# First attention: the low halves of a weight chunk one turn behind its high halves, and another order within a turn

**Profile.** One profiled execution on the slowest core, in us unless ns is written; L12 is line 12 of the kernel. 1 busy time (PEld: TensorE's weight loads), 2 busy tenths in 40 slices (PEclk: granted clock), 3 DMA queues, 4 the chain that ended last, 5 costly groups with the idle time before them and its releaser, 6 DMA issues.

```text
span 665.1 us, 13163 instructions
## 1 busy us (share of the span) xinstructions
PE 542.5 (82%) x3993; PEld 369.6 (56%) x3993; DVE 421.1 (63%) x1168; ACT 316.5 (48%) x751; POOL 125.6 (19%) x155
## 2 busy tenths in 40 slices
PE   6777568876299999999999479999898629999990
PEld 5655444443166666666666347676676326665660
DVE  3565545555067768878788556888885256774454
ACT  1444335445068755455555214565555207883220
POOL 4010020000560000000056510111110027202440
PEclk9767755559589999999999855999997759999995
DMA  8643334355764444535356381333342035620116
GB/s 239 207 142 118 141 110 138 133 160 182 252 156 151 143 134 126 170 97 150 137 180 217 111 219 70 93 95 96 112 132 75 16 127 148 189 96 26 64 65 181
DMA packets 35933, 89.77 MB, mean 135 GB/s; under 512 B 4584, under 2 KB 23472, under 8 KB 35840
## 3 DMA queue, kind: packets, MB, share of 16 engines
q1 hardware_dynamic: 31840, 77.94, 37.2%
q0 software_dynamic: 4032, 11.02, 5.7%
HBM read 68.10 MB, written 22.38 MB: 136 GB/s over the span
## 4 chain that ended last, share of the span: by engine, by line
PE 61%; DVE 20%; issue 6%; DMA 5%; ACT 4%; POOL 2%; SPq 1%; DVEq 0%; POOLq 0%; ACTq 0%
PE bank L771 25%; PE bank L794 11%; DVE region L1521 6%; PE bank L782 4%; PE bank L671 2%; PE bank L918 2%; DMA region<-normal_rows,gi 2%; PE bank L846 2%; PE bank L612 2%; PE bank L740 1%; PE bank L892 1%; DMA keys<-region 1%; PE bank L874 1%; DVE wlo L1225 1%; PE bank L694 1%
## 5 line engine op out<-in xcount | busy, mean ns | idle before, releaser
L771 PE MATMUL bank<-whi,region 128*128 x504 | 172.2, 384 | 0.1
L1225 DVE SCALAR_TENSOR_TENSOR wlo<-stage,whi 128x768 f16<-128x768 f32 x96 | 91.4, 958 | 39.4 <-ACT whi L966 38.9
L1086 ACT ACTIVATE sg<-bank 128x256 f32<-128x256 f32 x126 | 48.4, 384 | 103.7 <-PE bank L771 103.2
L771 PE MATMUL bank<-wlo,region 128*128 x252 | 96.8, 384 | 0.0
L1417 DVE SCALAR_TENSOR_TENSOR hh<-bank,sg 128x256 f32<-128x256 f32 x126 | 53.2, 422 | 59.2 <-ACT sg L1086 53.9
L525 POOL DMA_INDIRECT token_results<-region,si x42 | 47.9, 1140 | 209.2 <-DVE region L1431 208.0
L966 ACT ACTIVATE whi<-stage 128x768 f16<-128x768 f32 x96 | 80.6, 848 | 0.0
L1138 ACT ACTIVATE region<-bank 125x336 f32<-125x336 f32 x128 | 55.0, 455 | 46.0 <-PE bank L903 44.3
L771 PEld LDWEIGHTS bank<-whi,region 128*128 128x128 f16 x504 | 49.8, 99 | 48.4 <-issue 3.0
L1521 DVE TENSOR_REDUCE region<-bank 112x1 f32<-112x375 f32 x128 | 65.1, 538 | 9.9 <-PE bank L892 9.2
L794 PE MATMUL bank<-whi,hThi 128*128 x252 | 68.8, 273 | 1.1 <-DVE hTlo L1423 0.8
(11 more groups left out here) (234 smaller groups left out, 860.6 us busy)
## 6 DMA issues: line engine op xcount, KB each, us to landing
stage<-in_wst SPq DMA_DIRECT2D x48, 768.0 KB, 4.1
values<-region SPq DMA_DIRECT2D x8, 750.0 KB
wlo<-keys SPq DMA_DIRECT2D x8, 750.0 KB, 11.3
region<-values SPq DMA_DIRECT2D x8, 750.0 KB
keys<-region SPq DMA_DIRECT2D x24, 187.5 KB
whi<-token_results SPq DMA_DIRECT2D x16, 224.0 KB, 5.6
normal_rows<-xn SPq DMA_DIRECT2D x2, 896.0 KB, 6.3
normal_rows<-xn SPq DMA_DIRECT2D x8, 224.0 KB, 3.1
```

Of the source, the lines that this page charges most:

```text
L771: last = pe.matmul(pb[par][:, :], st[:, s, k, :], mvg[:, w, ds(off + k * 2 * FC, 2 * FC)], start=(n == 0), stop=(n == 3 * KD - 1))
L1086: nc.scalar.activation(sg[:, par, :], pb[par][:, 0:FC], ACT.Silu, scale=1.0 / WSCALE).then_inc(S("silu_ready"), 1)
L1225: nc.vector.scalar_tensor_tensor(wlo[:, w, at], stage[:, v, half * (EW // 2):(half + 1) * (EW // 2)], WSCALE, whi[:, w, at], ALU.mult, ALU ...
```

**Timings so far.**

- time, median of 3: 671.74 us (670.93 to 672.79)
- profiled execution: its time, its span: 666.86 us, 665.1 us
- busy over the span: TensorE, VectorE, ScalarE, GpSimd: 542.5, 421.1, 316.5, 125.6 us
- first context product starts: 18.55 us
- last logits written, end of the first attention: 91.69 us
- stretch 40 to 50 us: TensorE, VectorE, ScalarE busy: 7.31, 6.85, 4.22 us
- same stretch: granted TensorE clock, DMA share: 0.66, 0.35

**Computes.**

```python
x = x + xattn0(layernorm(x), ctx)     # 8 sequences, 112 queries, 375 keys, one head of width 256
x = x + moe0(layernorm(x))            # Sinkhorn routing, top 2 of 8 experts
x = x + xattn1(layernorm(x), ctx)     # 16 heads
x = x + moe1(layernorm(x))            # softmax routing, top 2 of 8 experts

def xattn0(x, c):
    q, k, v = x @ Wq + bq, c @ Wk + bk, c @ Wv + bv
    return softmax(q @ k.T) @ v
```

**Change tried.** In a turn t of the first attention, VectorE makes the low halves of chunk t-2 where it made those of chunk t-1, and does so behind the maximum of the scores (shift0) and no longer ahead of it. ScalarE makes the high halves of chunk t-2 where it made those of t-1, ahead of the copy of z, and copies the second norm's transpose ahead of the first's. TensorE transposes the next sequence's first norm ahead of the probabilities, and multiplies the scores ahead of the context product (mixed). VectorE reads the logits ahead of the second moments. Four constants that GpSimd writes stand behind its first two powers. The operations themselves, their sizes and their number stay as they are.

```diff
@@ -454,14 +454,16 @@
...
+            def constants_late():
...
@@ -489,6 +491,7 @@
                 if lay == 0:
                     root(0, False)
                     root(1, False)
+                    constants_late()
                     for t in range(B + 1):
                         if t + 2 < B:
                             root(t + 2, False)
@@ -636,16 +639,16 @@
             for t in range(B + 2):
                 if t < B:
                     folded(t)
+                if t + 1 < B:
+                    turn(t + 1, False)
                 if 0 <= t - 1 < B:
                     turn_p(t - 1)
-                if t + 1 < B:
-                    turn(t + 1, False)
+                if t < B:
+                    scores0(t)
+                if 0 <= t - 1 < B:
+                    mixed(t - 1)
                 if 0 <= t - 2:
                     turn(t - 2, True)
-                if 0 <= t - 1 < B:
-                    mixed(t - 1)
-                if t < B:
-                    scores0(t)
                 if 0 <= t - 1 < B:
                     out0(t - 1)
                 if 0 <= t - 2:
@@ -981,15 +984,16 @@
                     act.wait_ge(S("pT_ps"), t)
                     nc.scalar.copy(probsT[:, v, :, :].rearrange("p j t -> p (j t)"), pb[4 + v][0:KC, 0:NKC * T]
                                    ).then_inc(S("pT_sb"), 1)
-                if t + 1 < B:
-                    turned(t + 1, False)
                 if 0 <= t - 2:
-                    turned(t - 2, True)
+                    for half in range(2):
+                        w_hi((0, t - 2), (t - 2) % 2, (t - 2) // 2, half)
                 if 0 <= t - 1 < B:
                     act.wait_ge(S("z_ps"), t)
                     nc.scalar.copy(zT[:, v, :], pb[4 + v][:, 344:344 + T]).then_inc(S("z_sb"), 1)
-                    for half in range(2):
-                        w_hi((0, t - 1), (t - 1) % 2, (t - 1) // 2, half)
+                if 0 <= t - 2:
+                    turned(t - 2, True)
+                if t + 1 < B:
+                    turned(t + 1, False)
                 if t < B:
                     act.wait_ge(S("nb_ready"), t + 1)
                     nc.scalar.activation(probs[:, u, :], pb[u][0:T, 0:KEYS], ACT.Exp, bias=nb0[:, u, :],
@@ -1250,18 +1254,19 @@
                     if t % 2 == 0:
                         dve.wait_ge(S(f"x_in{t // 2 + 1}"), 16)
                     moments(t + 2, False)
-                if 0 <= t - 1 < B:
+                if t < B:
+                    shift0(t)
+                if 0 <= t - 2:
                     for half in range(2):
-                        w_lo(0, t - 1, t - 1, (t - 1) % 2, (t - 1) // 2, half)
+                        w_lo(0, t - 2, t - 2, (t - 2) % 2, (t - 2) // 2, half)
                 if t + 2 < B:
                     norm(t + 2, False)
-                if t < B:
-                    shift0(t)
                 if 0 <= t - 1 < B:
                     update0(t - 1)
-                    moments(t - 1, True)
                 if 0 <= t - 2:
                     logits(t - 2)
+                if 0 <= t - 1 < B:
+                    moments(t - 1, True)
             dve.wait_ge(S("la_ready"), B)
 
             def over_e(t):
```

More of the change, by code:

```diff
@@ L455, in _ @@
                                pattern=[[1, E], [-1, E]], channel_multiplier=0).then_inc(S("const"), 1)
[L457 to L464, removed]
+            def constants_late():
+                pool.iota(idf16[:].rearrange("p (k b) -> p k b", k=TOPK), [[NTOK, TOPK], [T, B]], base=1,
+                          channel_multiplier=1, allow_small_or_imprecise_dtypes=True).then_inc(S("const_late"), 1)
+                pool.iota(iota16[:], [[1, SLOTS], [0, B]], base=0, channel_multiplier=0,
+                          allow_small_or_imprecise_dtypes=True).then_inc(S("const_late"), 1)
+                pool.iota(tgrid16[:], [[SLOTS, TILES], [0, KB]], base=0, channel_multiplier=0,
+                          allow_small_or_imprecise_dtypes=True).then_inc(S("const_late"), 1)
+                pool.iota(dgrid[:], [[SLOTS, TILES]], base=TOPK * NTOK + 1, channel_multiplier=1,
+                          allow_small_or_imprecise_dtypes=True).then_inc(S("const_late"), 1)
             def root(b, second):
```

**Outcome.** Change in run time: -3.2%.

The kernel takes 650.27 us (median of 4, 647.47 to 651.96) where it took 671.34 us (median of 4): a ratio of 0.9678, 95% interval 0.964 to 0.9716. It is faster by 21.1 us; the forecast was 660 us, with a range from 655 to 667, so the direction was right and the gain was nearly twice the 12 us that was forecast.

What follows compares the result with a forecast made beforehand. The prediction took the first attention to be bound by one closed round per sequence through three engines, 9.10 us a turn. Seven turns at 1.7 us gave about 12 us; 671.7 less 12 made about 660 us, between 655 and 667.

Steps and rivals of the forecast that it cites:

- the low halves leave the round: First attention, each turn: low halves read older high halves behind the maximum, so VectorE's 2.35 us wait should go.
- VectorE's floor: First attention: VectorE's own work and remaining waits in a turn, put at 6.85 us against the old turn of 9.10.
- the allowance above the floor: First attention: VectorE and TensorE, both near full, would not mesh without gaps, so a turn was taken as 7.4 us.
- seven like turns: First attention: seven turns between eight pairs of low halves, each gaining 1.7 us, about 12 us together.
- the opening: First attention, first to second maximum: given no term of its own, counted as one of the turns gaining 1.7 us.
- the tail: End of the first attention: the last turns were said to keep their serial tail, with no gain counted.
- the gain reaches the end: Routing starts when the last logits are written, so the first attention's gain of about 12 us should shorten the kernel.
- The rival: First attention: z waits behind two high halves, the exponential behind z, TensorE stalls; turn 9.1 us, 672 us; chance of same 0.06.

**Why the direction was right and the size wrong.**

The main cause is the one that the prediction named: VectorE waited in every turn for a high half that hung, through the copy of z on ScalarE, on TensorE's context product, and made the low halves only then. These waits were 22.3 us in all. Moving nothing but the low halves to the turn behind, in the kernel before, took the time from 671.4 to 653.3 us. Making them find the high half late again, in the changed kernel, gave back a wait of 1.41 us a turn and a time of 662.1 us.

- **Right: the low halves leave the round, and little more than VectorE's own work is left.** The prediction took 6.75 us of other work and waits out of the old turn, added 0.1 us since the logits no longer fill part of the wait for GpSimd, and called 6.85 us VectorE's floor. The changed kernel has three full turns, with low halves and a first norm: 7.31, 6.77 and 6.87 us, 6.98 on average, where the old ones took 9.10. In that of 6.77 us the only wait is the 0.54 us for GpSimd. That the last one is so near to 6.85 is partly chance: its closing maximum came 0.03 us behind TensorE's scores, about 0.1 us later than VectorE alone would have had it.
- **Wrong: the allowance above the floor.** The step "Two engines so near to full won't mesh without gaps, so I take 7.4 us" put 0.55 us on each turn; the three full turns lie 0.13 us above 6.85 on average. The gap that it spoke of came in one of them: in that of 7.31 us TensorE ran at its slower durations without a pause, and the maximum waited 0.46 us for its scores. The three brought 6.35 us (27.30 less 20.95), not 5.1.
- **Wrong: seven like turns.** The forecast gave 1.7 us to each of seven turns, as if all were full ones. Since both halves of a chunk now come a turn later, the first of the six turns between the second and the eighth maximum has no low halves. TensorE's scores, which end at 25.98 us, set its closing maximum at 26.01; it took 6.53 us and brought 2.57, not 1.7. The last two of the six have no first norm left to make on VectorE and take 6.13 and 5.82 us. In the kernel before they were 8.78 and 9.00 us, because the shorter work only made the wait for the high half longer, 3.10 us in place of 2.35. They bring 5.83 us, not 3.4.
- **Wrong: the opening.** It was counted as one more turn of 1.7 us and brought 4.07. In the kernel before, the second maximum stood behind the first chunk's low halves, which waited 3.59 us for the high half. With the low halves alone moved, the stretch from the first to the second maximum fell from 8.02 to 6.10 us. With the new orders it is 3.95 us, whether both halves come a turn later or not; the scores there start at 17.99 us and no longer stand behind the first context product.
- **Nearly right, by two changes that offset each other: the tail, from the eighth maximum to the last logits.** It was said to stay and gave 1.29 us. Two more pairs of low halves, 3.66 us, fell into it, and its waits for the last high half and ahead of the last logits shrank by 4.84 us (3.10, and 2.08 less 0.34).
- **Right: the gain reaches the end.** The stage ends 19.95 us earlier by the traces and the kernel 21.1 us earlier by the medians.
- **The rival did not come true.** It had z and the exponential stall TensorE behind the high halves and the turn stay at 9.1 us. ScalarE makes both high halves while TensorE is at the scores and the context product, so z is hardly later for them: TensorE's output product waited 0.26 us for z in two of the turns.

The sum with its terms at measured size is 2.57 + 6.35 + 5.83 + 4.07 + 1.29 - 0.16 = 19.95 us, where the forecast had 1.7 + 5.1 + 3.4 + 1.7 and nothing for the last two. Of the 8.05 us between 19.95 and 11.9, 5.67 come from the turns that are unlike the full ones (0.87, 2.43 and 2.37), 1.25 from the allowance and the rest from the tail and the start.

Beside making the low halves one turn later, the new orders and the place behind the maximum add 3.0 us: 653.3 us with the low halves alone moved, 650.3 with all of the change. The six turns take 39.25 us together in the former and 39.43 in the latter, and the last logits are 1.8 us apart. They can carry the gain by themselves, though. With both halves of a chunk back in their old turn, and the rest of the change kept, the kernel took 649.7 us: with the high halves made early on ScalarE and the low halves behind the maximum, the wait goes without any lag. The low halves a turn later bring 18.1 us by themselves, the new orders and places 21.7, and both together 21.1. Which of the new places does it there was not tried one by one. TensorE's new order alone, on the kernel before, costs: 678.6 us, with the wait for the high half grown from 2.35 to 4.13 us, since it puts z behind the scores while the low halves still wait for it. What GpSimd's constants did was not tried by itself; the first maximum comes at 15.37 us before and 15.53 after, so nothing was gained there.

**What to carry to other kernels.**

When an engine with work to spare for others (here VectorE, 1.83 us of weight splitting a turn) sits idle just ahead of that work, look at what ended the wait: if it hangs on the round's last step, give the side work older data, or make its input earlier; here the round fell close to the busiest engine's own program. Take that floor, summed from the durations and the waits that remain, as the forecast. Put an allowance on it only for a wait that can be named, such as that for a second engine nearly as full when it runs at its slower durations (0.46 us in one turn of three here). Count the first and last turns by their own operations, since they have less work and may have had longer waits, and look where side work that is put off a turn ends up. An order that helps behind such a change can harm without it, so it is tried alone before it is credited.

**What the runs showed of the hardware that was not expected.**

The granted clock in the records did not always go with the durations. TensorE in the changed kernel (window, its length, busy time and count, granted clock, share and rate of DMA):

```profile
30.00:32.00 2.00, 2.00 (x12) 1.00 0.78 286
32.00:34.00 2.00, 2.00 (x8) 1.00 0.65 224
...
38.00:40.00 2.00, 1.81 (x13) 1.00 0.93 375
...
46.00:48.00 2.00, 2.00 (x9) 0.50 0.59 222
```

The scores took 1.46 us at 31.83 with a recorded clock of 1.00 (2.4 GHz), the same 1.46 us at 45.47 with 0.50 (1.2 GHz), and 0.85 us at 38.56 with 1.00. The Trainium skill, "TensorE: Matmul & The Clock Gate", Part 1, under "Seeing it yourself", says that the trace's events of the clock gate have been seen to be unreliable on trn2; this trace agrees. It moved the turns by little here: 6.77 and 6.87 us, with scores of 0.85 and of 1.46 us ahead of their last maximum. The turn through which TensorE kept its slower durations from end to end, under a recorded clock of 1.00, took 7.31.

The same code also met different clocks in different executions, far behind the change. Between the second attention's last maximum and the second router, 100 us and more before the end, the kernel before (profiled) showed:

```profile
510.00:515.00 5.00, 4.60 (x53) 0.50 0.02 5
515.00:520.00 5.00, 4.47 (x65) 0.75 0.00 0
520.00:525.00 5.00, 2.75 (x52) 0.94 0.16 46
```

and the changed kernel, in the windows 19.9 us earlier:

```profile
490.10:495.10 5.00, 4.60 (x49) 0.50 0.00 0
495.10:500.10 5.00, 4.47 (x42) 0.50 0.01 3
500.10:505.10 5.00, 4.12 (x62) 0.50 0.16 46
```

TensorE was as busy ahead of it, 4.60 us of 5, and the clock rose in the one and not in the other. From the last logits of the first attention to the tile table of the second routing it is 447.7 us in the former (539.2 less 91.5) and 451.2 us in the latter (522.8 less 71.6); the kernel without the lag, whose clock rose there too, has 447.4 us, and that with the low halves alone moved, whose clock did not, has 450.8 us (524.1 less 73.4, with a recorded clock of 0.50 all through that stretch). These 3.5 us are most of the difference between the gain of the stage, 19.95 us, and that of the two profiled executions, 14.9 us. Why it rose in some executions stays open.
